# Gate by groups of tiles, values and sums in one block of products, and b2 by VectorE in a gated attention and mixture-of-experts kernel

**Profile.** The page is one execution under the profiler, slowest core; times in us unless marked ns, Lnnn a source line. Parts: engine busy times, 40 slices in busy tenths (PEclk is TensorE's granted clock), DMA queues, the critical chain, the costliest instruction groups (busy, mean ns, idle before and its releaser), DMA issues.

```text
span 194.6 us, 6539 instructions
## 1 busy us (share of the span) xinstructions
PE 170.8 (88%) x2308; PEld 130.3 (67%) x2308; DVE 132.2 (68%) x535; ACT 102.8 (53%) x327; POOL 91.0 (47%) x157
## 2 busy tenths in 40 slices
PE   0569699999999999999999996669899999999980
PEld 0455356666666766667666674459799989999960
DVE  6542649899999999999988998875232444544420
ACT  2150326766577766686676553250555666555640
POOL 4361402466443677655864436561034454444552
PEclk9999999999999999999999999657999999999996
DMA  3218085899122221224600000012222122120000
GB/s 100 69 33 227 0 279 154 242 260 282 49 62 71 83 47 56 83 71 126 188 21 17 3 16 31 16 44 67 62 57 60 55 58 65 51 57 15 17 12 0
DMA packets 16072, 15.59 MB, mean 80 GB/s; under 512 B 2958, under 2 KB 13459, under 8 KB 16040
## 3 DMA queue, kind: packets, MB, share of 16 engines
q1 hardware_dynamic: 11608, 8.14, 16.0%
q10 hardware_dynamic: 3184, 4.90, 7.9%
q0 software_dynamic: 1248, 2.14, 3.4%
HBM read 8.32 MB, written 7.30 MB: 80 GB/s over the span
## 4 chain that ended last, share of the span: by engine, by line
PE 77%; DVE 5%; issue 4%; POOL 3%; ACT 1%; POOLq 1%; DVEq 0%
PE ps_S L924 12%; PE ps_PT L1081 10%; PE ps_O L981 8%; PE ps_PT L933 7%; PE ps_T L1060 7%; PE ps_QKV L1060 6%; PE ps_M L966 4%; PE ps_PT L870 4%; PE ps_S L913 3%; PE ps_T L996 2%; PE ps_QKV L884 2%; PE ps_T L1032 2%; PE ps_QKV L885 2%; PE ps_QKV L887 2%; PE ps_PT L1083 2%
## 5 line engine op out<-in xcount | busy, mean ns | idle before, releaser
L469 POOL DMA_INDIRECT out_dram<-res,idx x23 | 23.9, 1037 | 35.3 <-DVE idx L823 31.5
L492 ACT COPY probsT<-ps_PT 128x512 f32<-128x512 f32 x32 | 18.6, 586 | 25.5 <-PE ps_PT L933 25.5
L460 POOL DMA_INDIRECT token_rows<-x_all,slot x16 | 16.7, 1046 | 25.8 <-DVE x_all L764 23.6
L721 DVE TENSOR_REDUCE row_max<-ps_S 128x8 f32<-128x512 f32 x32 | 20.6, 685 | 7.9 <-PE ps_S L924 7.9
L842 DVE SCALAR_TENSOR_TENSOR res<-ps_PT,tok 128x128 f32<-128x128 f32 x23 | 8.1, 351 | 24.9 <-PE ps_PT L1083 24.9
L1081 PE MATMUL ps_PT<-w_sb,hidT 128*128 (+1 forms) x184 | 24.4, 276 | 0.0
L924 PE MATMUL ps_S<-k_st,qT 32*64 32x256 f32 x256 | 23.0, 432 | 1.4
L1081 PEld LDWEIGHTS ps_PT<-w_sb,hidT 128*128 128x128 f32 x184 | 22.4, 192 | 0.1
L933 PE MATMUL ps_PT<-ident,probs 128*128 128x128 f32 x128 | 21.0, 290 | 0.0
L407 POOL TENSOR_TENSOR k_st<-kT,own_head 128x512 f32<-128x512 f32 x16 | 16.7, 1045 | 8.8 <-ACT qT L507 8.6
L727 DVE TENSOR_TENSOR under_max<-ps_S,row_max 128x512 f32<-128x512 f32 x32 | 20.4, 680 | 0.0
(11 more groups left out here) (172 smaller groups left out, 378.9 us busy)
## 6 DMA issues: line engine op xcount, KB each, us to landing
token_rows<-zeros ACTq DMA_DIRECT2D x3, 1092.5 KB, 6.2
w_sb<-in_w_b_dram SPq DMA_DIRECT2D x8, 258.0 KB
w_sb<-in_w_dram SPq DMA_DIRECT2D x8, 256.0 KB
tok<-token_rows SPq DMA_DIRECT2D x23, 66.5 KB, 1.9
token_rows<-zeros ACTq DMA_DIRECT2D x1, 1311.0 KB, 6.8
cT<-in_ctx_T_dram SPq DMA_DIRECT2D x16, 64.0 KB, 2.1
x_all<-in_x_dram SPq DMA_DIRECT2D x1, 768.0 KB, 5.3
out_dram<-res,idx POOLq DMA_INDIRECT x23, 2.2
```

The lines of the kernel that those rows point to most:

```text
L469: nc.gpsimd.indirect_dma_start(out_rows, bass.IndirectOffsetOnAxis(ap=idx[:, j.n:j.n + 1], axis=0), res[j.of(4)][:], None, bounds_check=TO ...
L492: nc.scalar.copy(probsT[:, cols], ps_PT[:, cols]).then_inc(PT_read, 1)
L721: nc.vector.reduce_max(row_max[:, half * HP:half * HP + HP], ps_S[:, half * 512:half * 512 + 512].rearrange("p (h k) -> p h k", k=S), AX_X ...
```

**Starting point.**

| what | value |
|---|---|
| median of 3 runs | 196.55 us |
| profiled execution, its own time | 196.3 us |
| span in its trace | 194.6 us |
| TensorE busy | 170.8 us (88%) |
| VectorE busy | 132.2 us (68%) |
| ScalarE busy | 102.8 us (53%) |
| GpSimd busy | 91.0 us (47%) |
| granted TensorE clock, mean of the span | 0.966 |

**Task.**

```python
def attention(q, k, v, mask, ...):            # q = layernorm(x), k = v = ctx
    Q, K, V = (a @ w + b for each), split into 16 heads of 8
    scores = where(mask == 0, -1e9, Q K^T / sqrt(8))
    return (softmax(scores) @ V, heads joined) @ w_o + b_o

def ffn(x, ...):                              # x = layernorm(x), E = 8, F = 512
    wg_n = wg / max(norm(wg, axis=1), 1e-4)
    gates = softmax((x @ w_red) @ wg_n.T)
    idx = argmax(gates); score = gates[idx]
    h = gelu(x @ w1[idx] + b1[idx])           # exact gelu
    return (h @ w2[idx] + b2[idx]) * score

x = x + tanh(g_xattn) * attention(layernorm(x), ctx, ctx, mask, ...)
x = x + tanh(g_ffn) * ffn(layernorm(x), ...)
```

**Modification.**

- The gate works on groups of tiles (0-3, 4-7, 8-9, 10, 11, 12-13, 14, 15), one instruction of VectorE for all tiles of a group; the index search is replaced by a key that lets the first expert win.
- Values and sums are weighed in one block per tile. The sums take one product of 128 columns where two of 64 stood, and the output is laid out so that its projection is one product of 128 x 128 instead of four.
- x of tile t+2 is transposed between the two turns of scores of tile t, and not at the end of the step before.
- ScalarE takes the exponential in two halves.
- The loop ends five steps earlier; the rest has an order of its own on each engine, with warm-up products on TensorE. GpSimd scatters tiles 0 to 9 in pairs in steps 10, 11, 14, 15 and 16, and the other six behind the loop.
- b2 is loaded once to all partitions (512 KB in SBUF); VectorE adds b2 times the score to the tokens' rows ahead of the result, and the product with the cut b2 goes.

```diff
-        attention_steps = Steps(NT, ahead=4, behind=6)
+        attention_steps = Steps(NT, ahead=4, behind=1)
...
+        GROUPS = [Group(n, first, end) for n, (first, end) in
+                  enumerate(((0, 4), (4, 8), (8, 10), (10, 11), (11, 12), (12, 14), (14, 15), (15, 16)))]
+        SCATTERS = {10: (0, 1), 11: (2, 3), 14: (4, 5), 15: (6, 7), 16: (8, 9)}
+        group_of = [g for g in GROUPS for _ in range(g.size)]
+        def completes(t):
+            return group_of[t.n] if t and t.n == group_of[t.n].last else None
...
-                sp.dma_start(b2_spread[:], b2.rearrange("e (a c) -> (e a) c", c=E * D // P)).then_inc(ld_bias, 16)
+                sp.dma_start(b2_all[:], b2.rearrange("(o e) d -> o (e d)", o=1).to_broadcast([P, E * D])).then_inc(ld_bias, 16)
...
             attention_steps.run(attention)
+            add_bias(Tile(15))
+            scatter_rows(Tile(10))
+            norm_power(Tile(14))
+            norm_power(Tile(15))
+            for n in range(11, NT):
+                scatter_rows(Tile(n))
...
+                first, second = SCATTERS.get(step.base, (None, None))
                 t = step.tile(1)
                 if t:
                     spread_keys(t)
                 t = step.tile(-2)
                 if t:
-                    if not t.follows(1):
-                        pool.wait_ge(attn_bias_ready, 1)
-                    nc.gpsimd.tensor_tensor(x2_all[:, bass.ds(t.n, 1), 0:D].rearrange("p o d -> p (o d)"),
-                                            x_all[:, bass.ds(t.n, 1), :].rearrange("p o d -> p (o d)"),
-                                            attn_bias[:], ALU.add).then_inc(x2_base, 1)
+                    add_bias(t)
+                if first is not None:
+                    scatter_rows(Tile(first))
                 t = step.tile(-3)
                 if t:
-                    layer_norm_power(t, row_column(t, MEAN + 1, MEAN + 2), veps2, row_column(t, RSTD, RSTD + 1),
-                                     mv2_done, veps2_done, rstd2_done, None)
+                    norm_power(t)
                 t = step.tile(3)
                 if t:
-                    layer_norm_power(t, mv1[:, 1:2], veps1, rstd1[:], mv1_done, veps1_done, rstd1_done, xn_done)
+                    layer_norm_power(t, mv1[:, 1:2], veps1[:], rstd1[:], mv1_done, veps1_done, rstd1_done, xn_done)
                 if step.base == -1:
                     setup_gate()
                 if step.base == 0:
                     setup_rest()
-                t = step.tile(-6)
-                if t:
-                    pool.wait_ge(slot_ready, t.n + 1)
-                    pool.wait_ge(scale_done, t.n + 1)
-                    if not t.follows(1):
-                        pool.wait_ge(rows_clear, len(FILLS) * 16)
-                        pool.wait_ge(tokens_ready, 1)
-                    nc.gpsimd.indirect_dma_start(rows_dram, bass.IndirectOffsetOnAxis(ap=slot[:, t.n:t.n + 1], axis=0),
-                                                 row_column(t, 0, ROW), None,
-                                                 bounds_check=ROWS - 1, oob_is_err=False).then_inc(rows_stored, 16)
+                if second is not None:
+                    scatter_rows(Tile(second))
...
-                    act.wait_ge(shifted, 2 * t.n + 2)
-                    if t.follows(1):
-                        act.wait_ge(PT_done, 2 * t.n)
-                    nc.scalar.activation(probs[:], under_max[:], ACT.Exp).then_inc(probs_ready, 1)
+                    for half in range(2):
+                        act.wait_ge(shifted, 2 * t.n + 1 + half)
+                        if t.follows(1):
+                            act.wait_ge(PT_done, 2 * t.n - 1 + half)
+                        cols = slice(half * 512, half * 512 + 512)
+                        nc.scalar.activation(probs[:, cols], under_max[:, cols], ACT.Exp).then_inc(probs_ready, 1)
...
-                dve.wait_ge(ld_bias, 16)
-                then(nc.vector.tensor_copy(b2_cut[:, 0], b2_spread[:]))
-                then(nc.vector.tensor_tensor(b2_rest[:, 0], b2_spread[:], b2_cut[:, 0], ALU.subtract))
-                then(nc.vector.tensor_copy(b2_cut[:, 1], b2_rest[:, 0]))
-                then(nc.vector.tensor_tensor(b2_rest[:, 1], b2_rest[:, 0], b2_cut[:, 1], ALU.subtract))
-                nc.vector.tensor_copy(b2_cut[:, 2], b2_rest[:, 1]).then_inc(b2_cut_ready, 1)
...
+            def find_top(g):
+                dve.wait_ge(logits_done, g.end)
+                nc.vector.reduce_max(top[:, g.tiles], logits_at(g.first, g.end).rearrange("p (n e) -> p n e", e=E), AX_X).then_inc(top_done, 1)
+            def read_logits(g):
+                dve.wait_ge(top_done, g.n + 1)
+                nc.vector.tensor_tensor(under_top[:, g.tiles], logits_at(g.first, g.end).rearrange("p (n e) -> p n e", e=E), by_tile(top, g),
+                                        ALU.subtract).then_inc(logits_read, 1)
+            def find_keys(g):
+                dve.wait_ge(logits_read, g.n + 1)
+                nc.vector.scalar_tensor_tensor(out=gate_key[:, g.tiles], in0=under_top[:, g.tiles], scalar=0.0,
+                                               in1=first_wins[:].unsqueeze(1).to_broadcast([P, g.size, E]),
+                                               op0=ALU.is_ge, op1=ALU.mult).then_inc(key_done, 1)
+            def find_key_top(g):
+                dve.wait_ge(key_done, g.n + 1)
+                nc.vector.reduce_max(key_top[:, g.tiles], gate_key[:, g.tiles], AX_X).then_inc(key_top_done, 1)
+            def find_onehot(g):
+                dve.wait_ge(key_top_done, g.n + 1)
+                nc.vector.tensor_tensor(onehot[:, g.tiles], gate_key[:, g.tiles], by_tile(key_top, g), ALU.is_equal).then_inc(onehot_done, 1)
...
+            def gate(g):
+                find_top(g)
+                read_logits(g)
+                find_keys(g)
+                find_key_top(g)
+                find_onehot(g)
+            def place(g):
+                read_ranks(g)
+                sum_gates(g)
+                sum_slots(g)
+                find_scores(g)
+                find_slots(g)
+                if g.size > 1:
+                    count_group(g)
+                find_scales(g)
+                if g.last < NT - 1:
+                    add_seen(g)
...
+            add_attention(Tile(14))
+            row_stats(Tile(14))
+            row_mean(Tile(14))
+            dve.wait_ge(PV_done, NT)
+            nc.vector.reciprocal(recip[:], ps_O[:, P:2 * P]).then_inc(recip_done, 1)
+            find_quotients(Tile(15))
+            place(GROUPS[4])
+            add_attention(Tile(15))
+            row_stats(Tile(15))
+            row_mean(Tile(15))
+            normalise_rows(Tile(14))
+            gate(GROUPS[5])
+            normalise_rows(Tile(15))
+            place(GROUPS[5])
+            gate(GROUPS[6])
+            find_top(GROUPS[7])
+            read_ranks(GROUPS[6])
+            read_logits(GROUPS[7])
+            sum_slots(GROUPS[6])
+            find_keys(GROUPS[7])
+            add_seen(GROUPS[6])
+            find_key_top(GROUPS[7])
+            find_slots(GROUPS[6])
+            find_onehot(GROUPS[7])
+            sum_gates(GROUPS[6])
+            find_scores(GROUPS[6])
+            find_scales(GROUPS[6])
+            place(GROUPS[7])
...
+                if j:
+                    rows = tok[j.of(RING)]
+                    dve.wait_ge(tok_normal, j.n + 1)
+                    nc.vector.scalar_tensor_tensor(out=rows[:, 0:D], in0=b2_all[:, bass.ds(e * D, D)], scalar=rows[:, SCALE:SCALE + 1],
+                                                   in1=rows[:, 0:D], op0=ALU.mult, op1=ALU.add).then_inc(res_base, 1)
...
+            def transpose_x(step):
+                t = step.tile(2)
+                if t:
+                    pe.wait_ge(xn_done, t.n + 1)
+                    if not t.follows(1):
+                        pe.wait_ge(consts, 3)
+                    nc.tensor.transpose(ps_T[:, 0:P], xn_sb[:], ident[:]).then_inc(T_done, 1)
...
+            def project_output(t):
+                pe.wait_ge(O_ready, t.n + 1)
+                nc.tensor.matmul(ps_M[:, 2 * P:3 * P], o_sb[:], wo_t[:], start=True, stop=True).then_inc(attn_done, 1)
...
+            def find_ranks(g):
+                pe.wait_ge(onehot_done, g.n + 1)
+                if g.n:
+                    pe.wait_ge(seen_done, g.n)
+                    pe.wait_ge(ranks_read, g.n)
+                else:
+                    pe.wait_ge(seen_ready, 1)
+                nc.tensor.matmul(ranks_at(g), before_bf[:], onehot[:, g.tiles], start=True, stop=False, skip_group_check=True)
+                ins = nc.tensor.matmul(ranks_at(g), ones_bf[:], seen[:].unsqueeze(1).to_broadcast([P, g.size, E]),
+                                       start=False, stop=g.size == 1, skip_group_check=True)
+                for k in range(1, g.size):
+                    ins = nc.tensor.matmul(ranks_at(g, k), ones_bf[:],
```

(140 more changed lines are left out.)

331 lines of the change are left out of this document (161 added, 170 removed).

**Estimate beforehand.** The prediction took TensorE and VectorE together to bound the loop from the sixth tile on, and TensorE the experts. Sum: 196.5 - 7.5 - 1 - 3.4 + 1.5 + 0.4 = 186.5 us, range 182 to 191.5.

**After the run.** The kernel now needs 5.0% less time.

The changed kernel takes 186.92 us (median of 4 runs, 185.69 to 187.32) against 196.51 us for the kernel before (196.44 to 197.26): a ratio of 0.950, 95% interval 0.947 to 0.953. The span of the profiled execution fell from 194.6 to 185.4 us, by 9.2 us.

What follows compares the result with a forecast made beforehand.

Steps and rivals of the forecast that it cites:

- Experts: Experts' tiles: TensorE is bound; dropping the product with the cut b2, 4.9% of 68.6 us, gives -3.4 us.
- room for the added operation: Experts: VectorE can take the added b2 operation, so the -3.4 us holds.
- the broadcast of b2: Loading b2 ahead of most of x may cost a few tenths; +0.4 us in the sum.
- VectorE sets the new step of the loop: Attention loop: TensorE loses 0.9 us per step, VectorE less, so VectorE sets a step of about 5.5 us.
- The gate's 0.35 us per tile in every step: Loop, VectorE: gating one tile takes 1.03 us; in groups it should take about 0.35 us per tile.
- Eleven steps at -0.7: Attention loop from the sixth tile on: steps fall from 6.19 to about 5.5 us, giving -7.5 us.
- The steps before: Loop's earlier steps, without gating: perhaps -1 us.
- late powers: Late loop steps: paired scatters delay GpSimd's powers and each step waits; part of the 199 us case, slower at chance 0.04.
- Between loop and experts: Drain: five scatters behind the last normalisation, 8 us unhidden, against earlier attention addition and interleaved VectorE work; net +1.5 us.
- the estimate of 1.58: Drain: GpSimd issues a scatter every 1.58 us, 1.03 and 0.55 of issue.
- TensorE's savings: Loop, per step: sums' products save about 0.3 of 1.16 us, output product 0.58 to 0.22, ranks 0.2; together 0.9 us.

**Why the prediction came out at the right time, and where its steps missed.**

The forecast was 186.5 us with a range of 182 to 191.5; the time is 186.92. The total holds by luck, because misses cancel: the loop gained far less than forecast, the experts and the stretch between them more.

The main cause of the measured gain is that the b2 product left TensorE's path in the experts. That part alone, put into the kernel before, took it from 196.46 to 190.19 us, 6.3 us of the 9.6; in its trace the experts and the end shrink from 58.1 to 51.9 us. In the trace of the whole change they shrink by 5.0 us, as TensorE runs at the lower clock from 133.6 to 137.0 us, in the second tile (2.08 us for eight passes in place of 0.89). The attention loop gives 2.7 us and the stretch between loop and experts 1.5.

- **Experts: the mechanism right, the size too small.** The forecast took the product's own share of the chain, 3.4 us or 0.15 to 0.16 us per tile. The measured price is 0.27 us per tile (6.3 us over 23), and the step falls from 2.25 to 1.95 us, since the passes beside it get shorter as well (with w2 0.99 to about 0.9 us); why they do stays open. The forecast that VectorE has room for the added operation held. The few tenths that were put down for the broadcast of b2 did not show: with the b2 part alone the loop's last reciprocal came at 119.74 us, before at 119.86.
- **VectorE sets the new step of the loop: right.** With TensorE's products shortened alone in the kernel before, the time went to 199.33 us (ratio 1.017), and VectorE still worked 5.93 us in each step; that run also made VectorE wait 0.21 us more for the sums, as its order lets all values wait for the logits. In the changed kernel steps without gate work follow VectorE's chain at 5.12 us. The forecast of 5.5 us was too high there. It spread the gate evenly over the steps.
- **The gate's 0.35 us per tile in every step: this step failed.** A group's gate comes at once, in two neighbouring steps of 6.10 and 6.16 us against 5.03 to 5.12 without it (measured where the clock stayed up), 2.1 us per four tiles or 0.53 per tile. In the first of them TensorE waits 0.66 and 0.48 us for VectorE. Groups still pay: with the first twelve tiles gated one by one in the new order the kernel took 197.11 us against 182.52 with the groups, with steps of 5.9 to 7.7 us from the sixth on (7.06 and 7.07 us in two at a clock of 1.00) and waits of TensorE of 1.32 and 0.34 us in one of them. The mean comes out all the same: with the first scatters spread and TensorE's waits filled, the steps from tile 5 to tile 15 last 5.51 us on average, the 5.5 of the forecast. So the new step was within reach, and the change as made did not reach it, for the two reasons that follow.
- **"Eleven steps at -0.7": this step failed too, and it is the largest miss, -8.5 forecast for the loop against -2.7.** In the ten steps from tile 5 to tile 15 the loop gained 1.2 us (61.16 to 59.99) and not 7.5. The steps before gained 2.6 and not 1. The start came 0.25 us later and the way from the last scores to the last reciprocal took 0.84 us more; what brought either stays open. To tile 8 the loop had gained 5.9 us, then it lost 2.1. Scatters in pairs hold VectorE. Its normalisation took 1.62 and 1.88 us in place of 0.34, until GpSimd had done the second scatter and the spreading of keys right behind it, and TensorE idled 1.19 us. With the first four scatters in single steps ahead of the norms' powers the kernel took 182.52 us, 4.4 us less, and the three steps there took 5.03, 5.04 and 6.11 us in place of 6.16, 6.38 and 6.49. These three steps give 2.85 us; two earlier ones give 2.1 by the clock, of which the next point tells, and a later one takes 0.95 back by it (6.66 in place of 5.71). The forecast had named late powers as a danger and not this hold, and gave it no price in the sum. The Trainium skill, "SBUF — State Buffer", section "Who interferes with whom", states that a VectorE operation in a mode that takes both ports and a GpSimd instruction exclude each other, and that the later one waits in full. The trace agrees in that the normalisation of 1.88 us ended 0.10 us behind GpSimd's instruction, here the second of two in a row; that the normalisation runs in such a mode no run shows.
- **The clock was not in the forecast.** The kernel before ran its loop from 31 us on at a granted clock of 1.00. The changed one was at 0.50 (1.2 in place of 2.4 GHz) from 69 to 75 us and again from 90 to 92 us, after TensorE had idled 0.66 + 0.48 us and 1.19 us. With the first idle filled with small products the clock stayed up there and the two steps behind it took 6.10 and 6.17 us in place of 6.97 and 7.37; the kernel took 184.71 us. It is not a certain consequence. With the scatters spread and the idle unfilled the clock stayed up at the same place, and with TensorE's products shortened alone TensorE idled 0.83 us in step after step, and once 1.22 us, at a clock of 1.00. With scatters spread and waits filled the time, 183.12 us, is not better than 182.52. So the first stretch at the lower clock costs about 2 us in the trace of the changed kernel; what the second costs was not separated from the hold, and what decides whether an idle is followed by a fall stays open. The Trainium skill, "TensorE: Matmul & The Clock Gate", section "HAM oscillation — how this bites in real kernels", tells of products that run at the lower clock after TensorE has waited for a DMA. The falls at 69 and 89 us come in that order, though here TensorE waited for VectorE.
- **Between loop and experts: the wrong sign, +1.5 forecast, -1.45 measured.** The five scatters behind the last normalisation stand 1.27 to 1.95 us apart (121.0, 122.95, 124.22, 125.55, 126.82), near the estimate of 1.58. But the kernel before already had four scatters behind its last normalisation, and the way from there to the last scatter grew by 0.7 us only (5.19 to 5.92). The way from the last reciprocal to the last normalisation shrank by 2.1 us (5.86 to 3.75), where the forecast named a gain and gave it no price of its own. So the last scatter starts 9.7 us behind the last reciprocal where it was 11.1 us, and these 1.4 us are nearly the whole gain. The warm-up products are not: those of the kernel before stood 6.45 us in its chain, but ended only 0.3 us behind the first tokens' normalisation. The new order was not run alone.
- **TensorE's savings were partly over-sized.** Values and sums last 1.03 us (80.14 to 81.17 us) in place of 1.16, not 0.3 less, and the output product 0.22 us as estimated. It mattered little, as VectorE sets the step.

**What to carry to other kernels.**

Read a step's gain from the step that has the work, not from the average: work that is gathered into groups comes in bursts, and another engine may wait for the burst. When an engine off the path (here GpSimd) gets two instructions in a row, look at what the busiest engine does in that time, and spread them over steps that have room. And a small product between large ones can cost more than its own slot, here 0.27 us for 0.15: price it by the cadence with and without it.

**What the runs showed of the hardware that was not expected.**

- A 128 x 128 VectorE operation from SBUF to SBUF took 1.62, 1.88 and 1.90 us where two GpSimd instructions ran in a row, with 0.03 us between them. Where it began during the spreading of keys alone it took 0.48 to 1.09 us and ended mostly 0.1 us behind that, and with GpSimd idle at its start 0.33 to 0.35. Begun 0.34 us into a scatter, it was held once (1.88 us) and once not (0.34 us).
- After idles of 0.66 + 0.48 us and of 1.19 us TensorE's granted clock fell from 1.00 to 0.50 within about 1 us, and stayed there 6.8 and about 3 us though TensorE was busy. In the traces of other variants of the kernel idles of 0.66 + 0.48 us and of 1.22 us, and one of 0.83 us in each of eight steps, passed at a clock of 1.00.
- A bf16 product of three rows among fp32 products took 0.15 us itself and 0.27 us of each tile's time.
